# Transformer layer with routed experts on one core: unit loads in parts, first layers ahead of the gelus, near stores on ScalarE's queue

## Chip, cores and metric

One core of one Trainium2 chip. The metric is the device time of one execution in microseconds, the median of several.

## What is computed

`L0_attn_x` is 8 x 512 x 128, in f32. The layer is `x + attention(xn) + ffn(xn)`:

```python
xn = _layernorm(x, axis=-1)
# attention: 16 heads of 8, rotary on q and k, causal
scores = jnp.einsum('bhqd,bhkd->bhqk', q, k)
rel_idx = jnp.clip(pos[None, :] - pos[:, None], -MAX_REL_POS, MAX_REL_POS) + MAX_REL_POS   # 32 to either side
rel = rel_emb[rel_idx]
scores = scores + jnp.einsum('bhqd,qkd->bhqk', q, rel)
attn = jax.nn.softmax(scores, axis=-1)                      # after the causal mask
ctx = jnp.einsum('bhqk,bhkd->bhqd', attn, v)
ctx = ctx + jnp.einsum('bhqk,qkd->bhqd', attn, rel)
out = ctx.transpose(0, 2, 1, 3).reshape(B, L, MODEL_DIM) @ w_o.T
# ffn: 8 experts, the best 2 of each token
h = jax.nn.gelu(jnp.einsum('bsd,edf->ebsf', x, W1) + b1[:, None, None, :], approximate=False)
y_e = jnp.einsum('ebsf,efd->ebsd', h, W2) + b2[:, None, None, :]
y = jnp.einsum('ebsd,bse->bsd', y_e, P_norm)
```

## The kernel before

Attention runs as 16 units (a batch element and half of its heads) of 24 steps. In a step TensorE makes a block of scores of 32 queries of 4 by 1 or 2 heads in PSUM (three buffers `S`), VectorE takes the row maxima, ScalarE the exponentials and row sums into one of two buffers `P`, and VectorE transposes them for the products with the values. A unit has four quarters of query blocks, which end with steps 4, 8, 16 and 24; at the end of each the near probabilities (a window of 64 keys) are stored to `near_d` in two transfers, and after the fourth a skewed load brings them back as `band` for the relative part. ScalarE may write a buffer `P` again only when its earlier stores have landed. Tokens are routed to experts on the chip, scattered by GpSimd to `xg_d`, and worked through in 18 bursts of four blocks (71 blocks) placed among the steps; the outputs are gathered and mixed in at the end (`XC`). One list of items, `schedule()`, sets the order of every engine, and SyncE issues nearly all direct transfers in that order, with the waits of each in front of it.

Of the kernel before, what the change touches and what calls it, by code (L numbers as in the profile page):

```python
# [8 lines left out]
C = 32  # L9
# [24 lines left out]
FFN_AT, FFN_STEP = 3 * NK + 6, 13  # L34
# [16 lines left out]
def projections(b):  # L51
    return [f"{n}{b}" for n in ("k", "ks", "q", "qs", "v")] + ([("LX", b + 1)] if b < B - 1 else []) + [f"qr{NI * b + i}" for i in range(NI)]


def schedule():

    its, side, held = [], [], []

    def step():
        if held:  # L60
            its.append(("D", held.pop()))
        if side:
            x = side.pop(0)
            if isinstance(x, tuple):
                its.append(x)
            elif x:
                its.append(("M", x))
                held.append(x)

    def flush():  # L70
        while side or held:
            step()

    def both(*names):
        its.extend([y for n in names for y in (("M", n), ("D", n))])

    def gate(c):
        its.extend([("L", c), ("M", f"xT{c}"), ("D", f"xT{c}"), ("GT", c)])

    def burst(q):  # L80
        blocks = range(4 * q, min(4 * q + 4, NBLK))
        if held:
            its.append(("D", held.pop()))
        its.append(("FR", q))
        for n in blocks:
            its.append(("M", f"h{n}"))
            if n > 4 * q:
                its.append(("M", f"y{n - 1}"))
            its.append(("D", f"h{n}"))
            if n > 4 * q:  # L90
                its.append(("D", f"y{n - 1}"))
                if n - 1 + NW < NBLK:
                    its.append(("FL", n - 1 + NW))
        if q + 1 < NQ:
            both(f"fT{q + 1}")
            if q + 2 < NQ:
                its.append(("FX", q + 2))
        its.extend([("M", f"y{blocks[-1]}"), ("D", f"y{blocks[-1]}")])
        if blocks[-1] + NW < NBLK:
            its.append(("FL", blocks[-1] + NW))  # L100

    gate(0)
    both("k0", "ks0")
    its.append(("L", 1))
    both("q0", "qs0")
    its.append(("L", 2))
    its.append(("M", "v0"))
    its.append(("D", "v0"))
    both("qr0", "qr1", "qr2", "qr3")
    its.extend([("LS", 0), ("VZ", 0), ("VZ", 1)])  # L110
    for c in range(1, B):
        its.extend(([("L", c)] if c > 2 else []) + [("M", f"xT{c}"), ("D", f"xT{c}"), ("GT", c)])
    its.extend([("LS", 1), ("LX", 1), ("Z",)])
    route = {1: 0, 3: 1, 5: 2, 7: 3, 9: 4, 11: 5}
    bursts = {FFN_AT + FFN_STEP * q: q for q in range(NQ)}
    last = NK * U
    for p in range(last + LT + 2):
        u, k = divmod(p, NK)
        if p < last:
            its.append(("S", u, k))  # L120
            for Q in range(4):
                if k == ENDS[Q] - 1:
                    its.append(("NS", u, Q))
        if LT <= p < last + LT:
            its.append(("T", *divmod(p - LT, NK)))
        if p > LT:
            u_, k_ = divmod(p - LT - 1, NK)
            if k_ + 1 in ENDS:
                its.append(("PV", u_, ENDS.index(k_ + 1)))
        if p >= last:  # L130
            continue
        if k == 0 and 0 < u < U - 1:
            its.append(("LS", u + 1))
        if k == 3 and u:
            its.append(("RS", u - 1))
        if k == 5 and 0 < u < U - 1:
            its.append(("VZ", u + 1))
        if k == 4 and u % 2 == 0:
            if u:
                side.append(("XB", u // 2 - 1))  # L140
            if u < U - 2:
                side.extend(projections(u // 2 + 1))
        if k == 9 and u:
            its.append(("BD", u - 1))
        if k == 10 and u:
            its.extend([("RV", u - 1), ("M", f"rs{u - 1}"), ("D", f"rs{u - 1}")])
        if k == 12 and u and u % 2 == 0:
            side.extend([f"o{u // 2 - 1}"])
        if p in route:
            if route[p] == 3:  # L150
                both("tot0")
            its.append(("RT", route[p]))
        if 12 <= p < 44:
            its.append(("SC", p - 12))
        if p == 60:
            its.extend([("FX", 0)] + [("FL", i) for i in range(NW)])
            both("fT0")
            its.append(("FX", 1))
        if p in bursts:
            burst(bursts[p])  # L160
        if p > NK * 13 + 4 and (p - NK * 13) % 10 == 5 and (p - NK * 13) // 10 < B - 2:
            its.append(("XC", (p - NK * 13) // 10))
        step()
    flush()
    its.extend([("XC", B - 2), ("XB", B - 1), ("XC", B - 1), ("RS", U - 1), ("BD", U - 1), ("RV", U - 1)])
    both(f"rs{U - 1}", f"o{B - 1}")
    return its


def layer_kernel(nc, x, wq, wqs, wk, wks, wv, wo, cos_t, sin_t, rel_q, rel_q0, rel_v, rel_v0, rel_0,  # L170
# [10 lines left out]
    with ctx:  # L181
# [113 lines left out]
        nchain, rs_ready, cx_free = sem("nchain"), sem("rs_ready"), sem("cx_free")  # L295
# [39 lines left out]
        def _(sp):  # L335
# [41 lines left out]
            def load_unit(u):  # L377
                b, hb = divmod(u, 2)
                i = u % SLOTS
                after(sp, s_filled, NK * (u - 1))  # L380
                sp.wait_ge(parts_out[1], 16 * (b + 1))
                src = part_q[b % 2].rearrange("r d (a h g) t -> (r d) a h g t", a=A, h=2)[:, :, hb].rearrange("p a g t -> p a (g t)")
                row = qst[i][:, :, :]
                for s in range(PARTS):
                    dst = bass.AP(row.tensor, row.offset + s * 2 * A * L, [[PARTS * 2 * A * L, 24], [1, 2 * A * L]])
                    sp.dma_start(dst, src).then_inc(stacks_in[i], 16)
                sp.wait_ge(parts_out[0], 48 * (b + 1))
                src = part_k[b % 2].rearrange("d s (a h g) t -> (d s) a h g t", a=A, h=2)[:, :, hb].rearrange("p a g t -> p a (g t)")
                for r in range(PARTS):
                    sp.dma_start(kst[i][24 * r:24 * r + 24], src).then_inc(stacks_in[i], 16)  # L390
                sp.wait_ge(bias_out, 32 * (b + 1))
                for a in range(A):
                    sp.dma_start(bias_s[u % 2][C * a:C * a + C].rearrange("p w g -> p (w g)"), bias_rows(u % 2, a)).then_inc(bias_in[u % 2], 16)

            for x_ in items:
                if x_[0] == "LX":
                    b = x_[1]
                    sp.wait_ge(xnT_out[b], 16)
                    sp.wait_ge(vT_ready, b)
# [10 lines left out]
                elif x_[0] == "D":  # L410
# [4 lines left out]
                    elif head == "ks":  # L415
                        store_parts(n, 0)
                    elif head == "qs":
                        store_parts(n, 1)
                    elif head == "qr" and n % NI == NI - 1:
                        store_bias(n // NI)  # L420
# [6 lines left out]
                    elif head == "y" and (n % 4 == 3 or n == NBLK - 1):  # L427
                        q = n // 4
                        sp.wait_ge(y_ready, n + 1)
                        sp.dma_start(y_d.rearrange("(q i p) d -> q p i d", i=4, p=128)[q], y_s).then_inc(y_out, 16)  # L430
                elif x_[0] == "LS":
                    load_unit(x_[1])
# [6 lines left out]
                elif x_[0] == "NS":  # L439
                    u, Q = x_[1:]  # L440
                    w, pitch = WQ[Q % 2], JG * WIN + R
                    sp.wait_ge(s_exped, NK * u + ENDS[Q])
                    if Q == 0:
                        after(sp, band_in, 64 * (u - 1))
                    if u == 0 and Q == 0:
                        sp.wait_ge(pool_set, 2)
                    p_, n_ = P[Q % 2][:, :], near_d[u % 2]
                    for g in range(2):
                        src = bass.AP(p_.tensor, p_.offset + g * w + 4 * Q * C, [[C + 8 * w, 128], [2 * w + C, 4], [1, WIN]])
                        dst = bass.AP(n_.tensor, n_.offset + (8 * Q + g) * WIN, [[pitch, 128], [2 * WIN, 4], [1, WIN]])  # L450
                        sp.dma_start(dst, src).then_inc(near_out[Q % 2], 16)
# [99 lines left out]
        def _(act):  # L551
            act.wait_ge(consts, 16 * len(loads))
            for x_ in items:
                if x_[0] == "D":
# [3 lines left out]
                    if head in ("xT", "v", "qr", "h"):  # L558
# [8 lines left out]
                    elif head == "v":  # L567
                        after(act, vt_done, n)
                        nc.scalar.activation(vT_s[:, :], m[:, :], ACT.Identity, bias=rel0_s[:, 0:1]).then_inc(vT_ready, 1)
                        act.wait_ge(vT_ready, n + 1)  # L570
                        act.sem_inc(drained(name), 1)  # L571
# [11 lines left out]
                    elif head == "h":  # L583
                        act.wait_ge(w1_in[n % NW], 16 * (n // NW + 1))
                        after(act, y_ready, n - 1)
# [8 lines left out]
                elif x_[0] == "S":  # L594
# [18 lines left out]
        def _(dve):  # L613
# [165 lines left out]
            for x_ in items:  # L779
# [4 lines left out]
                elif x_[0] == "D":  # L784
# [15 lines left out]
                    elif head == "rs":  # L800
                        wait_filled(dve, name)
                        dve.wait_ge(rv_done, n + 1)
                        dve.wait_ge(pv_done, 4 * (n + 1))
                        after(dve, z_ready, n // 2)
                        nc.vector.tensor_copy(cn_s[n % 2][:, :], bank(name)[:, :]).then_inc(drained(name), 1)  # L805
                        dve.wait_ge(drained(name), turns[name] // NM + 1)
# [263 lines left out]
```

## Time and profile before

| | |
|---|---|
| time, median of 3 | 1069.59 us (1068.93 to 1077.88) |
| profiled execution | 1072.33 us, span 1070.5 us |
| busy: TensorE, VectorE, ScalarE, GpSimd | 659.1, 530.7, 435.4, 327.4 us |
| granted TensorE clock, mean | 0.794 |
| exponentials, L608 | 512, 246.1 us, mean 486 ns |
| transfers, mean | 134 GB/s |

The time is that of an execution; the span is that of its records. Busy time sums an engine's instructions without waits or the issuing of transfers. In the rows, PE is TensorE's matmul, PEld its weight load, DVE VectorE, ACT ScalarE, POOL GpSimd, SPq SyncE's instruction queue, and L608 line 608.

### The profile page before, as it was taken

To read this page: it belongs to the slowest core of one execution; us is meant where nothing else is said; L and a number is where in the kernel's file an instruction comes from. 1 tells how busy PE (TensorE), PEld (TensorE's weight loads), DVE (VectorE), ACT (ScalarE), POOL (GpSimd) and SP (SyncE) were. 2 spreads that over 40 slices of the span, in tenths; PEclk is the share of its full clock that TensorE was granted. 3 is DMA by queue.
4 is the path that set the end of the run, shared out by engine and by line. 5 is a ranking of instruction groups with operands and counts; after the bars stand their busy time and mean duration, and the time that the engine had idled before them with its cause. 6 is when DMAs were issued, how large, how long until landed. Compare 5 with 4: busy or idle time off the path is not lost. (4 is left out here: it accounts for less than half of the span.)

```text
span 1070.5 us, 25537 instructions
## 1 busy us (share of the span) xinstructions
PE 659.1 (62%) x10380; PEld 479.7 (45%) x10380; DVE 530.7 (50%) x1215; ACT 435.4 (41%) x1394; POOL 327.4 (31%) x321
## 2 busy tenths in 40 slices
PE   3546655247784774868777776887388672516551
PEld 1433423025553653737565565666265451314330
DVE  2447764136551653455445555455455362627553
ACT  0221532115563544545456355556355351314330
POOL 2604577440123221141212421251011415224402
PEclk9658878568897997788968889799879885758766
DMA  7585471584756465564937557484724546273531
GB/s 227 130 213 200 122 174 54 144 203 122 158 112 143 131 150 124 119 145 131 181 103 125 148 149 173 104 201 142 149 80 99 127 109 150 63 143 101 112 58 49
DMA packets 206532, 143.61 MB, mean 134 GB/s; under 512 B 142992, under 2 KB 181008, under 8 KB 204112
## 3 DMA queue, kind: packets, MB, share of 16 engines
q1 hardware_dynamic: 196640, 110.17, 44.0%
q0 software_dynamic: 9776, 31.81, 10.6%
q8 instruction: 83, 1.36, 0.5%
q14 instruction: 33, 0.27, 0.1%
HBM read 90.82 MB, written 53.28 MB: 135 GB/s over the span
## 5 line engine op out<-in xcount | busy, mean ns | idle before, releaser
L608 ACT ACTIVATE P<-S,nmax 128x160 f32<-128x160 f32 (+15 forms) x512 | 246.1, 486 | 480.7 <-DVE nmax L738 193.8
L934 PE MATMUL S<-kst,qst 72*32 72x32 bf16 (+15 forms) x2048 | 155.1, 316 | 160.2 <-ACT P L608 157.4
L759 DVE STREAM_TRANSPOSE PT<-P 128x320 f32<-128x320 f32 (+11 forms) x384 | 206.8, 539 | 74.1 <-ACT P L608 74.1
L942 PE MATMUL S<-bias_s,id_s 128*32 128x64 f32 (+1 forms) x3072 | 192.9, 327 | 0.0
L934 PEld LDWEIGHTS S<-kst,qst 72*32 72x32 bf16 x2048 | 65.1, 105 | 252.4 <-ACT P L608 208.5
L538 POOL DMA_INDIRECT ffn<-in_w1x,widx x71 | 67.6, 952 | 339.2 <-DVE ffn L819 334.4
L738 DVE TENSOR_REDUCE nmax<-S 128x1 f32<-128x288 f32 (+7 forms) x256 | 140.2, 548 | 52.9 <-PE S L942 50.7
L957 PE MATMUL CX<-PT,vz 128*32 128x128 f32 (+3 forms) x2560 | 108.6, 330 | 82.3 <-DVE PT L759 82.3
L957 PEld LDWEIGHTS CX<-PT,vz 128*32 128x32 f32 x2560 | 93.5, 143 | 108.6 <-DVE PT L759 104.1
L915 PE MATMUL M<-w_s,ffn 128*128 x568 | 90.5, 310 | 79.4 <-ACT ffn L587 39.0
L915 PEld LDWEIGHTS M<-w_s,ffn 128*128 128x128 f32 x568 | 80.5, 219 | 87.0 <-issue 87.0
L942 PEld LDWEIGHTS S<-bias_s,id_s 128*32 128x32 f32 x3072 | 111.4, 123 | 11.9 <-issue 2.9
L819 DVE TENSOR_TENSOR ffn<-M,ffn 128x128 f32<-128x128 f32 x71 | 20.7, 292 | 175.7 <-PE M L915 175.7
L587 ACT ACTIVATE ffn<-M,ffn 128x128 f32<-128x128 f32 x284 | 80.9, 368 | 54.2 <-PE M L912 50.3
L608 ACT ACTIVATION_READ_ACCUMULATOR P<-S,nmax 128x1 f32 x512 | 100.9, 197 | 0.0
L547 POOL DMA_INDIRECT ffn<-y_d,slot_i x64 | 62.0, 970 | 101.8 <-DVE ffn L850 86.8
L741 DVE TENSOR_REDUCE nmax<-S 128x2 f32<-128x64 f32 (+7 forms) x128 | 55.5, 434 | 69.8 <-PE S L942 69.5
L912 PE MATMUL M<-ffn 128*128 128x128 f32 x568 | 89.0, 315 | 1.6 <-ACTq L571 1.2
L912 PEld LDWEIGHTS M<-ffn 128*128 128x128 f32 x568 | 83.1, 228 | 6.4 <-issue 6.4
L531 POOL DMA_INDIRECT xg_d<-w_s,slot_i x64 | 61.6, 962 | 26.9 <-issue 19.1
L523 POOL TENSOR_TENSOR vz<-v_s,head_s 128x1024 f32<-128x1024 f32 x16 | 30.3, 1894 | 125.9 <-PE CX L957 124.0
L488 POOL TENSOR_TENSOR rot<-rot_a,rot_b 128x512 f32<-128x512 f32 x16 | 20.3, 1267 | 114.2 <-DVEq L653 114.2
(122 smaller groups left out, 626.2 us busy)
## 6 DMA issues: line engine op xcount, KB each, us to landing
bias_s<-bias_d SPq DMA_DIRECT2D x64, 264.0 KB, 8.6
near_d<-P SPq DMA_DIRECT2D x128, 128.0 KB
qst<-part_q SPq DMA_DIRECT2D x48, 192.0 KB
kst<-part_k SPq DMA_DIRECT2D x48, 192.0 KB
bias_d<-qr_s SPq DMA_DIRECT2D x16, 528.0 KB
band<-near_d SPq DMA_DIRECT2D x64, 128.0 KB
xg_d<-band SPq DMA_DIRECT2D x9, 512.0 KB, 12.4
ffn<-xg_d SPq DMA_DIRECT2D x18, 256.0 KB, 5.1
```

The source lines that it names most:

```text
L531: nc.gpsimd.indirect_dma_start(out=xg_d, out_offset=bass.IndirectOffsetOnAxis(ap=slot_i[:, k, t:t + 1], axis=0), in_=xn_all[:, t, :], in_o ...
L538: nc.gpsimd.indirect_dma_start(out=w1s[blk % NW][:, :], out_offset=None, in_=w1x, in_offset=bass.IndirectOffsetOnAxis(ap=widx[:, blk:blk + ...
L547: nc.gpsimd.indirect_dma_start(out=gat[k][:, t, :], out_offset=None, in_=y_d, in_offset=bass.IndirectOffsetOnAxis(ap=slot_i[:, k, NI * b + ...
L587: nc.scalar.activation(hT[n % 2][:, f, :], m[:, 128 * f:128 * f + 128], ACT.Gelu, bias=w1s[n % NW][:, F + f:F + f + 1]).then_inc(gelu_done, 1)
L608: ins = nc.scalar.activation(P[Q % 2][:, base:base + n], S[s % NS][:, 256 * o:256 * o + n], ACT.Exp, bias=nmax[:, s % NS, g:g + 1], accum_ ...
L738: nc.vector.tensor_reduce(nmax[:, s % NS, gs_[0]:gs_[0] + 1], S[s % NS][:, 0:n], axis=AX.X, op=ALU.max, negate=True).then_inc(s_reduced, 1)
L759: nc.vector.transpose(dst, src).then_inc(t_done, 1)
L912: last = mm(part(f), w1s[n % NW][:, 128 * f:128 * f + 128], xgT[n // 4 % 2][:, 128 * (n % 4):128 * (n % 4) + 128], start=True, stop=True)
L915: last = mm(part(0), hT[n % 2][:, f, :], w2_s[:, bass.ds(regs["w"][n % 4] + D * f, D)], start=(f == 0), stop=(f == FC - 1))
L934: mm(m[C * a:C * a + C, 256 * o:256 * o + n], qst[i][0:KS, 2 * a + g, C * j:C * j + C], kst[i][0:KS, 2 * a + g, 0:n], start=(o == 0), stop ...
L942: last = mm(dst, id_s[:, C * a:C * a + C], near, start=False, stop=True, skip_group_check=True)
L957: last = mm(CX[hb][r0:r0 + C, 128 * Q + lo:128 * Q + 128], vz[u % 2][:, kb, g, :], PT[Q % 2][:, g, kb, lo:128], start=(Q == 0 and kb < 2), ...
```

## The change

The load of a unit (`LS`) is split in three items (q stacks, k stacks, bias), issued at steps 8, 10 and 14 of the unit before; the stores of the k parts, q parts and bias become items of their own (`SK`, `SQ`, `SB`) at fixed distances from the projections, which are spread differently. A burst starts with three first layers (`h`), then come a step's scores, and only then gelus and second layers (`y`); the exponentials of that step (`E`) are put behind the burst. Bursts come every 11 steps (13 before), products with values one step later, the next token load (`FX`) six steps after the burst, and the mixing of the outputs (`XC`) every 12 steps inside the loop, its last two no longer behind it. The two near stores of a quarter are issued by ScalarE on its own queue. The copy of the broadcast row sums (`rs`) goes from VectorE to ScalarE.

```diff
-FFN_AT, FFN_STEP = 3 * NK + 6, 13
+LV = 3
+FFN_AT, FFN_STEP = 3 * NK + 6, 11
+XC_AT, XC_STEP = 12 * NK + 6, 12
@@ projections
-    return [f"{n}{b}" for n in ("k", "ks", "q", "qs", "v")] + ([("LX", b + 1)] if b < B - 1 else []) + [f"qr{NI * b + i}" for i in range(NI)]
+    names = [f"k{b}", f"ks{b}", f"v{b}", None, None, None, f"q{b}", f"qs{b}"] + ([("LX", b + 1)] if b < B - 1 else []) + [None, None]
+    return names + [f"qr{NI * b + i}" for i in range(NI)]
@@ schedule
-    def burst(q):
-        blocks = range(4 * q, min(4 * q + 4, NBLK))
+    def burst_start(q):
         if held:
             its.append(("D", held.pop()))
         its.append(("FR", q))
-        for n in blocks:
-            its.append(("M", f"h{n}"))
-            if n > 4 * q:
-                its.append(("M", f"y{n - 1}"))
-            its.append(("D", f"h{n}"))
-            if n > 4 * q:
-                its.append(("D", f"y{n - 1}"))
...
+        its.extend([("M", f"h{n}") for n in range(4 * q, min(4 * q + 3, NBLK))])
+
+    def burst(q):
+        n = 4 * q
+        order = [("D", "h", 0), ("M", "y", 0), ("D", "h", 1), ("M", "h", 3), ("D", "h", 2), ("M", "y", 1), ("D", "y", 0), ("D", "h", 3),
+                 ("M", "y", 2), ("D", "y", 1), ("M", "fT", 1), ("M", "y", 3), ("D", "fT", 1), ("D", "y", 2), ("D", "y", 3)]
...
-    for p in range(last + LT + 2):
+    late = []
+    for p in range(last + LT + LV + 1):
         u, k = divmod(p, NK)
+        if p in bursts:
+            burst_start(bursts[p])
         if p < last:
             its.append(("S", u, k))
-            for Q in range(4):
-                if k == ENDS[Q] - 1:
-                    its.append(("NS", u, Q))
+            late.append(("E", u, k))
+        if p - 1 in bursts:
+            burst(bursts[p - 1])
+        if p not in bursts:
+            its.extend(late)
+            for x, u_, k_ in late:
+                for Q in range(4):
+                    if k_ == ENDS[Q] - 1:
+                        its.append(("NS", u_, Q))
+            late = []
...
-        if k == 0 and 0 < u < U - 1:
-            its.append(("LS", u + 1))
-        if k == 3 and u:
+        if u and k in (8, 10, 14) and u < U - 1:
+            its.append(("LS", 3 * (u + 1) + (8, 10, 14).index(k)))
+        if k == 6 and u:
             its.append(("RS", u - 1))
-        if k == 5 and 0 < u < U - 1:
+        if k == 7 and 0 < u < U - 1:
             its.append(("VZ", u + 1))
...
+                due.extend([(p + 8, ("SK", b)), (p + 18, ("SQ", b)), (p + 20, ("SB", b))])
...
-        if p in bursts:
-            burst(bursts[p])
-        if p > NK * 13 + 4 and (p - NK * 13) % 10 == 5 and (p - NK * 13) // 10 < B - 2:
-            its.append(("XC", (p - NK * 13) // 10))
-        step()
-    flush()
-    its.extend([("XC", B - 2), ("XB", B - 1), ("XC", B - 1), ("RS", U - 1), ("BD", U - 1), ("RV", U - 1)])
+        if p - 6 in bursts and bursts[p - 6] + 2 < NQ:
+            its.append(("FX", bursts[p - 6] + 2))
+        if p >= XC_AT and (p - XC_AT) % XC_STEP == 0 and (p - XC_AT) // XC_STEP < B:
+            b = (p - XC_AT) // XC_STEP
+            its.extend(([("XB", b)] if b == B - 1 else []) + [("XC", b)])
+        if p not in bursts:
+            step()
+    its.extend([("RS", U - 1), ("BD", U - 1), ("RV", U - 1)])
@@ sync, NS (the two stores leave it; the band loads of quarter 3 stay)
-                    sp.wait_ge(s_exped, NK * u + ENDS[Q])
-                    if Q == 0:
-                        after(sp, band_in, 64 * (u - 1))
...
-                        sp.dma_start(dst, src).then_inc(near_out[Q % 2], 16)
@@ scalar
-                        after(act, y_ready, n - 1)
+                        if n > 1:
+                            wait_filled(act, f"y{n - 2}")
...
+                elif x_[0] == "NS":
+                    u, Q = x_[1:]
+                    w, pitch = WQ[Q % 2], JG * WIN + R
+                    act.wait_ge(s_exped, NK * u + ENDS[Q])
+                    if Q == 0:
+                        after(act, band_in, 64 * (u - 1))
...
+                    for g in range(2):
...
+                        nc.scalar.dma_start(dst, src).then_inc(near_out[Q % 2], 16)
+                elif x_[0] == "E":
```

## Rows read from the trace of the kernel before

**Rows 1.** Waits, whole span: engine line waited for: us in total, times, longest.

```profile
PEld S L934 <- ACT P L608: 208.5, 145, 29.1
...
ACT P L608 <- DMA near_d<-P: 144.1, 12, 31.1
```

**Rows 2.** Waits of SyncE's queue; then timeline (start us, us, instruction) near the end.

```profile
SPq L438 <- DVE ffn L811: 166.0, 15, 18.5
...
SPq L363 <- POOL q_part_s L497: 49.9, 7, 9.7
SPq L404 <- DMA xg_d<-w_s,slot_i: 37.8, 1, 37.8
...
1000.26 5.85 SPq L451 DMA_DIRECT2D near_d<-P  x4
...
1037.59 2.12 SPq L460 DMA_DIRECT2D band<-near_d  x3
```

**Rows 3.** Waits of the bursts, whole span; then timeline at the end.

```profile
ACT ffn L587 <- PE M L912: 50.3, 36, 2.7
...
PE M L915 <- ACT ffn L587: 39.0, 6, 14.1
...
1060.41 1.08 PE L965 MATMUL CX<-bandT,relv_s 128*32 128x256 f32 x8 [21.42 <-DVE bandT L777]
```

More of the change, by code:

```diff
@@ L51, in projections @@
 def projections(b):
-    return [f"{n}{b}" for n in ("k", "ks", "q", "qs", "v")] + ([("LX", b + 1)] if b < B - 1 else []) + [f"qr{NI * b + i}" for i in range(NI)]
+    names = [f"k{b}", f"ks{b}", f"v{b}", None, None, None, f"q{b}", f"qs{b}"] + ([("LX", b + 1)] if b < B - 1 else []) + [None, None]
+    return names + [f"qr{NI * b + i}" for i in range(NI)]
 def schedule():
-    its, side, held = [], [], []
+    its, side, held, due = [], [], [], []
     def step():
@@ L68, in step @@
                 held.append(x)
-    def flush():
-        while side or held:
-            step()
     def both(*names):
         its.extend([y for n in names for y in (("M", n), ("D", n))])
-    def gate(c):
-        its.extend([("L", c), ("M", f"xT{c}"), ("D", f"xT{c}"), ("GT", c)])
-    def burst(q):
-        blocks = range(4 * q, min(4 * q + 4, NBLK))
+    def burst_start(q):
         if held:
@@ L84, in burst @@
         its.append(("FR", q))
-        for n in blocks:
-            its.append(("M", f"h{n}"))
-            if n > 4 * q:
-                its.append(("M", f"y{n - 1}"))
-            its.append(("D", f"h{n}"))
-            if n > 4 * q:
-                its.append(("D", f"y{n - 1}"))
[L92 to L102, printed above, removed]
+        its.extend([("M", f"h{n}") for n in range(4 * q, min(4 * q + 3, NBLK))])
[3 more added lines that the diff above has]
+                 ("M", "y", 2), ("D", "y", 1), ("M", "fT", 1), ("M", "y", 3), ("D", "fT", 1), ("D", "y", 2), ("D", "y", 3)]
+        for what, head, i in order:
+            if head == "fT":
+                if q + 1 < NQ:
+                    its.append((what, f"fT{q + 1}"))
+            elif n + i < NBLK:
+                its.append((what, f"{head}{n + i}"))
+                if what == "D" and head == "y" and n + i + NW < NBLK:
+                    its.append(("FL", n + i + NW))
@@ L103, in schedule @@
+    its.extend([("L", 0), ("M", "xT0"), ("D", "xT0"), ("GT", 0)])
     both("k0", "ks0")
+    its.append(("SK", 0))
     its.append(("L", 1))
     both("q0", "qs0")
+    its.append(("SQ", 0))
     its.append(("L", 2))
-    its.append(("M", "v0"))
-    its.append(("D", "v0"))
+    both("v0")
     both("qr0", "qr1", "qr2", "qr3")
-    its.extend([("LS", 0), ("VZ", 0), ("VZ", 1)])
+    its.extend([("SB", 0), ("LS", 0), ("LS", 1), ("LS", 2), ("VZ", 0), ("VZ", 1)])
     for c in range(1, B):
         its.extend(([("L", c)] if c > 2 else []) + [("M", f"xT{c}"), ("D", f"xT{c}"), ("GT", c)])
-    its.extend([("LS", 1), ("LX", 1), ("Z",)])
+    its.extend([("LS", 3), ("LS", 4), ("LS", 5), ("LX", 1), ("Z",)])
@@ L114, in schedule @@
     route = {1: 0, 3: 1, 5: 2, 7: 3, 9: 4, 11: 5}
-    bursts = {FFN_AT + FFN_STEP * q: q for q in range(NQ)}
+    bursts = {}
+    for q in range(NQ):
+        p = FFN_AT + FFN_STEP * q
+        bursts[p + (p % NK == 10)] = q
     last = NK * U
-    for p in range(last + LT + 2):
+    late = []
+    for p in range(last + LT + LV + 1):
         u, k = divmod(p, NK)
+        if p in bursts:
+            burst_start(bursts[p])
         if p < last:
             its.append(("S", u, k))
-            for Q in range(4):
-                if k == ENDS[Q] - 1:
-                    its.append(("NS", u, Q))
+            late.append(("E", u, k))
[8 more added lines that the diff above has]
+            late = []
@@ L124, in schedule @@
         if LT <= p < last + LT:
             its.append(("T", *divmod(p - LT, NK)))
-        if p > LT:
-            u_, k_ = divmod(p - LT - 1, NK)
+        if p >= LT + LV:
+            u_, k_ = divmod(p - LT - LV, NK)
             if k_ + 1 in ENDS:
                 its.append(("PV", u_, ENDS.index(k_ + 1)))
+        for at, x in [d for d in due if d[0] == p]:
+            its.append(x)
         if p >= last:
             continue
-        if k == 0 and 0 < u < U - 1:
-            its.append(("LS", u + 1))
@@ L134, in schedule @@
-        if k == 3 and u:
+        if u and k in (8, 10, 14) and u < U - 1:
+            its.append(("LS", 3 * (u + 1) + (8, 10, 14).index(k)))
+        if k == 6 and u:
             its.append(("RS", u - 1))
-        if k == 5 and 0 < u < U - 1:
+        if k == 7 and 0 < u < U - 1:
             its.append(("VZ", u + 1))
         if k == 4 and u % 2 == 0:
+            b = u // 2 + 1
             if u:
-                side.append(("XB", u // 2 - 1))
-            if u < U - 2:
-                side.extend(projections(u // 2 + 1))
+                side.append(("XB", b - 2))
+            if b < B:
+                side.extend(projections(b))
+                due.extend([(p + 8, ("SK", b)), (p + 18, ("SQ", b)), (p + 20, ("SB", b))])
@@ L158, in schedule @@
             its.append(("FX", 1))
-        if p in bursts:
-            burst(bursts[p])
-        if p > NK * 13 + 4 and (p - NK * 13) % 10 == 5 and (p - NK * 13) // 10 < B - 2:
-            its.append(("XC", (p - NK * 13) // 10))
-        step()
-    flush()
-    its.extend([("XC", B - 2), ("XB", B - 1), ("XC", B - 1), ("RS", U - 1), ("BD", U - 1), ("RV", U - 1)])
+        if p - 6 in bursts and bursts[p - 6] + 2 < NQ:
[6 more added lines that the diff above has]
+    its.extend([("RS", U - 1), ("BD", U - 1), ("RV", U - 1)])
     both(f"rs{U - 1}", f"o{B - 1}")
@@ L294, in layer_kernel @@
         near_out, band_in, bandT_ready, rv_done = [sem(f"near_out{i}") for i in range(2)], sem("band_in"), sem("bandT_ready"), sem("rv_done")
-        nchain, rs_ready, cx_free = sem("nchain"), sem("rs_ready"), sem("cx_free")
+        nchain, rs_ready, rb_ready, cx_free = sem("nchain"), sem("rs_ready"), sem("rb_ready"), sem("cx_free")
         xb_in, gat_in, z_ready, zchain, out_done = sem("xb_in"), sem("gat_in"), sem("z_ready"), sem("zchain"), sem("out_done")
@@ L375, in store_bias, with load_unit @@
                     sp.dma_start(skew, qr_s[:, hb].rearrange("p r g -> p (r g)")).then_inc(bias_out, 16)
-            def load_unit(u):
+            def load_unit(u, what):
                 b, hb = divmod(u, 2)
@@ L380, in load_unit @@
                 after(sp, s_filled, NK * (u - 1))
[L381 to L393, printed above, removed]
+                if what == 0:
+                    sp.wait_ge(parts_out[1], 16 * (b + 1))
+                    src = part_q[b % 2].rearrange("r d (a h g) t -> (r d) a h g t", a=A, h=2)[:, :, hb].rearrange("p a g t -> p a (g t)")
+                    row = qst[i][:, :, :]
+                    for s in range(PARTS):
+                        dst = bass.AP(row.tensor, row.offset + s * 2 * A * L, [[PARTS * 2 * A * L, 24], [1, 2 * A * L]])
+                        sp.dma_start(dst, src).then_inc(stacks_in[i], 16)
+                elif what == 1:
+                    sp.wait_ge(parts_out[0], 48 * (b + 1))
+                    src = part_k[b % 2].rearrange("d s (a h g) t -> (d s) a h g t", a=A, h=2)[:, :, hb].rearrange("p a g t -> p a (g t)")
+                    for r in range(PARTS):
+                        sp.dma_start(kst[i][24 * r:24 * r + 24], src).then_inc(stacks_in[i], 16)
+                else:
+                    sp.wait_ge(bias_out, 32 * (b + 1))
+                    for a in range(A):
+                        sp.dma_start(bias_s[u % 2][C * a:C * a + C].rearrange("p w g -> p (w g)"), bias_rows(u % 2, a)).then_inc(bias_in[u % 2], 16)
             for x_ in items:
@@ L398, in _ @@
                     sp.wait_ge(xnT_out[b], 16)
+                    n = turns[f"qs{b - 1}"]
+                    sp.wait_ge(m_filled[n % NM], n // NM + 1)
                     sp.wait_ge(vT_ready, b)
@@ L414, in _ @@
                         sp.dma_start(xnT_d[n], stage[n]).then_inc(xnT_out[n], 16)
[L415 to L420, printed above, removed]
                     elif head == "o":
@@ L430, in _ @@
                         sp.dma_start(y_d.rearrange("(q i p) d -> q p i d", i=4, p=128)[q], y_s).then_inc(y_out, 16)
+                elif x_[0] == "SK":
+                    store_parts(x_[1], 0)
+                elif x_[0] == "SQ":
+                    store_parts(x_[1], 1)
+                elif x_[0] == "SB":
+                    store_bias(x_[1])
                 elif x_[0] == "LS":
-                    load_unit(x_[1])
+                    load_unit(*divmod(x_[1], 3))
                 elif x_[0] == "FX":
@@ L440, in _ @@
                     u, Q = x_[1:]
-                    w, pitch = WQ[Q % 2], JG * WIN + R
-                    sp.wait_ge(s_exped, NK * u + ENDS[Q])
-                    if Q == 0:
-                        after(sp, band_in, 64 * (u - 1))
[L445 to L450, printed above, removed]
-                        sp.dma_start(dst, src).then_inc(near_out[Q % 2], 16)
+                    n_, pitch = near_d[u % 2], JG * WIN + R
                     if Q == 3:
@@ L557, in _ @@
                     m = bank(name)
-                    if head in ("xT", "v", "qr", "h"):
+                    if head in ("xT", "v", "qr", "h", "rs"):
                         wait_filled(act, name)
@@ L570, in _ @@
                         act.wait_ge(vT_ready, n + 1)
+                        act.sem_inc(drained(name), 1)
+                    elif head == "rs":
+                        after(act, z_ready, n // 2)
+                        nc.scalar.activation(cn_s[n % 2][:, :], m[:, :], ACT.Copy).then_inc(rb_ready, 1)
+                        act.wait_ge(rb_ready, n + 1)
                         act.sem_inc(drained(name), 1)
@@ L593, in _ @@
                     nc.scalar.activation(temp(1, NT, E), temp(0, NT, E), ACT.Exp).then_inc(gate_exp, 1)
-                elif x_[0] == "S":
+                elif x_[0] == "NS":
[4 more added lines that the diff above has]
+                        after(act, band_in, 64 * (u - 1))
+                    if u == 0 and Q == 0:
+                        act.wait_ge(pool_set, 2)
+                    p_, n_ = P[Q % 2][:, :], near_d[u % 2]
+                    for g in range(2):
+                        src = bass.AP(p_.tensor, p_.offset + g * w + 4 * Q * C, [[C + 8 * w, 128], [2 * w + C, 4], [1, WIN]])
+                        dst = bass.AP(n_.tensor, n_.offset + (8 * Q + g) * WIN, [[pitch, 128], [2 * WIN, 4], [1, WIN]])
+                        nc.scalar.dma_start(dst, src).then_inc(near_out[Q % 2], 16)
+                elif x_[0] == "E":
                     u, k = x_[1:]
@@ L800, in _ @@
                     elif head == "rs":
-                        wait_filled(dve, name)
+                        dve.wait_ge(rb_ready, n + 1)
                         dve.wait_ge(rv_done, n + 1)
                         dve.wait_ge(pv_done, 4 * (n + 1))
-                        after(dve, z_ready, n // 2)
-                        nc.vector.tensor_copy(cn_s[n % 2][:, :], bank(name)[:, :]).then_inc(drained(name), 1)
-                        dve.wait_ge(drained(name), turns[name] // NM + 1)
                         nc.vector.tensor_tensor(cn_s[n % 2][:, :], CX[n % 2][:, :], cn_s[n % 2][:, :], ALU.mult).then_inc(cx_free, 1)
```

## The prediction

> Where the change acts, the softmax steps are held less by any engine's work than by ScalarE being stopped. It is busy for 435.4 us, yet it waits 144.1 us, in 12 waits, for stores of near probabilities to free a probability buffer, and TensorE's scores wait for it in turn [rows 1]. These stores stand on SyncE's in-order queue behind other waits: 166.0 us for the copy of transposed tokens before the next token load, 49.9 us for q parts, 37.8 us for the scatters [rows 2]. ScalarE issuing the stores itself breaks that chain. The scatter wait stays on SyncE and can still delay band and unit loads, so I count 105 of the 144 us back.
>
> With first layers issued ahead of the gelus and scores between, the burst's hand-overs shrink: ScalarE waits 50.3 us for first layers, TensorE 39.0 us for gelus [rows 3]; I count 30 us of the two, which overlap in part. At the end the mixing of the last outputs moves inside the unit loop: TensorE stands 21.42 us before the last band product, mostly for a gather and the band transpose [rows 3]; I count 12 us.
>
> Against this, ScalarE gets 128 issues. Three band issues fill 2.12 us of SyncE and four near issues 5.85 us, the latter perhaps with a wait inside [rows 2], so 0.7 us each is my estimate, 90 us in all, plus a wait for its own last exponential. In steps without a burst ScalarE is nearly full, so I count 50 us of it on the path. The sum is 1069.6 - 105 - 30 - 12 + 50 = 973 us.
>
> The strongest way to the other side: an issue costs ScalarE the 1.46 us that four in 5.85 us would give, 187 us all on the path, while the scatters, late unit loads and slow gathers keep half of the waits; with 72 us returned from the stores and 30 from the rest the kernel would take 1155 us.
>
> I predict 973 us, 925 to 1035 us, with chances of 0.88 for faster by over 1%, 0.05 within 1% and 0.07 slower.

## The result and the profile after

The kernel after takes 953.9 us (median of four, 951.22 to 963.95), the kernel before beside it 1072.4 us: a ratio of 0.891 (95% interval 0.883 to 0.899), 118.5 us less. The ratios leave out runs in a slower state of the chip, here the longest of the four of two experiments below, while the medians keep all four. The profiled execution took 953.31 us with a span of 951.5 us and a mean granted TensorE clock of 0.813 (0.794 before).

ScalarE's waits for the row maxima in the kernel before, over the whole span (engine line waited for: us in total, times, longest):

```profile
ACT P L608 <- DVE nmax L738: 193.8, 205, 9.2
ACT P L608 <- DVE nmax L741: 137.3, 60, 24.7
```

The same view of the kernel after, with the lines that answer to [rows 1] and [rows 3]:

```profile
ACT P L634 <- DVE nmax L764: 208.4, 170, 23.4
PEld S L957 <- ACT P L634: 165.4, 147, 9.0
...
PE S L957 <- ACT P L634: 116.5, 105, 8.8
ACT P L634 <- DVE nmax L767: 91.8, 58, 9.2
...
PE CX L988 <- DVE bandT L803: 80.5, 15, 37.6
...
ACT ffn L600 <- PE M L938: 44.0, 35, 3.0
...
PE M L938 <- ACTq L603: 27.1, 25, 4.2
...
ACT P L634 <- DMA near_d<-P: 15.9, 5, 5.0
...
ACT ffn L600 <- PE M L935: 0.4, 2, 0.2
```

ScalarE's waits for near stores fell from 144.1 to 15.9 us. In the bursts (line 935 makes the first layers, line 938 the second), ScalarE's waits for first layers went from 50.3 us to 0.4 us. In their place its gelus wait 44.0 us for the second layers of two blocks earlier, whose input buffer they write again. TensorE's waits for gelus ahead of second layers went from 39.0 to 27.1 us. Two lines stand out. The waits for the row maxima fell only from 331.1 us (193.8 + 137.3) to 300.2 us (208.4 + 91.8). And the product with the transposed band now makes TensorE wait 80.5 us in 15 waits, where it waited 22.2 us in 6 before.

SyncE's queue in the kernel after, as in [rows 2]:

```profile
SPq L441 <- DVE ffn L842: 223.4, 18, 27.4
SPq L328 <- DMA near_d<-P: 144.2, 14, 25.3
...
SPq L421 <- DMA xg_d<-w_s,slot_i: 55.9, 1, 55.9
```

SyncE no longer issues the near stores, but it still waits for them to land: 144.2 us here, 37.6 us before. And the near stores themselves, on ScalarE's queue (line engine operation, count: ns min/median/max of an issue, first and last start):

```profile
L619 ACTq DMA_DIRECT2D near_d<-P x128: 366/494/1737, 68.8 to 932.1; - x128
```

A median issue is 494 ns, so 128 of them are about 63 us of ScalarE; summed in the trace they are 67.6 us.

Last, TensorE's waits ahead of the products with the values, over the whole span, in the kernel before and then in the kernel after. Section "The change" calls these products one step later; in the code they move by two, from three steps behind their last scores to five.

```profile
PE CX L957 <- DVE PT L759: 82.3, 56, 7.5
```

```profile
PE CX L980 <- DVE PT L785: 3.7, 1, 3.7
```

TensorE stood 82.3 us, in 56 of the 64 products, until VectorE had transposed the last probabilities; after, 3.7 us.

### The profile page after: what moved, and what is told of

It reads as the page before. It is cut to its first block and busy times, and to the rows that moved or that the text cites. A ratio compares the mean times of both kernels' runs of the same rounds, so it can differ in the third digit from the quotient of the medians.

```text
span 951.5 us, 25582 instructions
## 1 busy us (share of the span) xinstructions
PE 641.9 (67%) x10380; PEld 459.4 (48%) x10380; DVE 524.5 (55%) x1199; ACT 442.5 (47%) x1410; POOL 327.3 (34%) x321
## 3 DMA queue, kind: packets, MB, share of 16 engines
q1 hardware_dynamic: 129056, 93.39, 40.4%
## 5 line engine op out<-in xcount | busy, mean ns | idle before, releaser
L634 ACT ACTIVATE P<-S,nmax 128x160 f32<-128x160 f32 (+15 forms) x512 | 245.7, 486 | 352.5 <-DVE nmax L764 208.4
L957 PE MATMUL S<-kst,qst 72*32 72x32 bf16 (+15 forms) x2048 | 151.5, 317 | 118.1 <-ACT P L634 116.5
L957 PEld LDWEIGHTS S<-kst,qst 72*32 72x32 bf16 x2048 | 57.3, 102 | 222.5 <-ACT P L634 165.4
L545 POOL DMA_INDIRECT ffn<-in_w1x,widx x71 | 67.6, 952 | 272.6 <-DVE ffn L842 265.0
L965 PEld LDWEIGHTS S<-bias_s,id_s 128*32 128x32 f32 x3072 | 107.1, 124 | 17.7 <-issue 7.8
L938 PE MATMUL M<-w_s,ffn 128*128 x568 | 80.0, 292 | 27.1 <-ACTq L603 27.1
L980 PE MATMUL CX<-PT,vz 128*32 128x128 f32 (+3 forms) x2560 | 94.9, 299 | 4.8 <-DVE PT L785 3.7
L980 PEld LDWEIGHTS CX<-PT,vz 128*32 128x32 f32 x2560 | 89.0, 132 | 9.7 <-DVE PT L785 4.2
L938 PEld LDWEIGHTS M<-w_s,ffn 128*128 128x128 f32 x568 | 71.7, 201 | 36.4 <-issue 36.1
L935 PE MATMUL M<-ffn 128*128 128x128 f32 x568 | 80.5, 301 | 1.8 <-DVE rot_a L673 1.1
L935 PEld LDWEIGHTS M<-ffn 128*128 128x128 f32 x568 | 75.4, 213 | 8.8 <-issue 8.5
L988 PE MATMUL CX<-bandT,relv_s 128*32 128x256 f32 x128 | 16.4, 604 | 80.5 <-DVE bandT L803 80.5
```

The costliest lines, as they stand in the source:

```text
L545: nc.gpsimd.indirect_dma_start(out=w1s[blk % NW][:, :], out_offset=None, in_=w1x, in_offset=bass.IndirectOffsetOnAxis(ap=widx[:, blk:blk + ...
L634: ins = nc.scalar.activation(P[Q % 2][:, base:base + n], S[s % NS][:, 256 * o:256 * o + n], ACT.Exp, bias=nmax[:, s % NS, g:g + 1], accum_ ...
L935: last = mm(part(f), w1s[n % NW][:, 128 * f:128 * f + 128], xgT[n // 4 % 2][:, 128 * (n % 4):128 * (n % 4) + 128], start=True, stop=True)
L938: last = mm(part(0), hT[n % 2][:, f, :], w2_s[:, bass.ds(regs["w"][n % 4] + D * f, D)], start=(f == 0), stop=(f == FC - 1))
L957: mm(m[C * a:C * a + C, 256 * o:256 * o + n], qst[i][0:KS, 2 * a + g, C * j:C * j + C], kst[i][0:KS, 2 * a + g, 0:n], start=(o == 0), stop ...
L965: last = mm(dst, id_s[:, C * a:C * a + C], near, start=False, stop=True, skip_group_check=True)
```

## The kernel before, looked at again: what held the near stores

SyncE mostly stood ready for the near stores: the longest line of its waits in the kernel before is the one for their exponentials, in front of 39 of the 64 quarters.

```profile
SPq L451 <- ACT P L608: 209.6, 39, 12.0
```

It was late at the start of a unit. SyncE's queue in the kernel before, one boundary of two units (start us, us, instruction):

```profile
384.42 1.06 SPq L451 DMA_DIRECT2D near_d<-P  x2
388.49 3.49 SPq L460 DMA_DIRECT2D band<-near_d  x4
392.07 2.43 SPq L386 DMA_DIRECT2D qst<-part_q  x3
394.54 2.36 SPq L390 DMA_DIRECT2D kst<-part_k  x3
396.95 3.33 SPq L393 DMA_DIRECT2D bias_s<-bias_d  x4
400.39 3.46 SPq L451 DMA_DIRECT2D near_d<-P  x4
```

and ScalarE's next wait for a near store:

```profile
409.91 0.50 ACT L608 ACTIVATE P<-S,nmax 128x288 f32<-128x288 f32 x1 [15.15 <-DMA near_d<-P]
```

The unit's first row maxima were taken at 384.08 us, and the exponentials of its fourth step, which quarter 0's store waits for, were done at 389.5 us. Between the last store of one unit and the first two of the next stand four band loads, which first wait for that last store to land, and the ten issues of a unit load, 8.3 us almost without a gap. The stores of quarters 0 and 1 then leave together (x4), and the exponential of the ninth step (288 keys) waits 15.15 us until quarter 0's has landed. From 283 us on all nine waits of this kind stand at a 128x288 exponential. The three ahead of that, before and around the scatters, are 12.1, 31.1 and 16.6 us.

The ten issues are not all of the delay. The store was issued at 400.39 us, 10.9 us after its exponentials, and the exponential behind it began only at 409.91 us. The issues of near stores took long themselves: 24 of the 128 took over 1 us, 68.0 us together, one of them, at 328.6 us and soon behind a unit load, 6.55 us. With the unit loads moved (below), 7 took over 1 us, 15.5 us together. So the load held the stores by its place in the queue and perhaps also by its transfers, which were still under way; no run separates the two, and moving the load takes away both.

## Experiments

All times are medians of four beside the kernel before on the same chip. That took 1072.9 us beside the first four runs, 1074.1 us beside the next two and 1073.8 us beside the last two. Three theories went in: A, the stores' place on SyncE is the main cause; B, the burst order and the mixing inside the loop are; C, the unit loads' place ahead of the first store is. Line numbers differ between the kernels. In the code, `...` marks lines left out, and the comments are put in here.

### stores_alone

```diff
...
-                        sp.dma_start(dst, src).then_inc(near_out[Q % 2], 16)    # sync, NS
...
+                        nc.scalar.dma_start(dst, src).then_inc(near_out[Q % 2], 16)    # scalar, NS, right after its exponential
```

> The kernel before with one change: the two near stores of a quarter are issued by ScalarE on its own queue, at the same place of the order. If the stores' place on SyncE is the main cause (theory A), the 144 us of ScalarE's waits for near stores fall below 30 us and the time falls by 50 to 90 us, to 980 to 1020 us. If the burst order and the mixing inside the loop made most of the gain (theory B), the time falls by less than 30 us, to above 1040 us, as the waits come back as waits for loads and bands that still stand on SyncE.

Measured: 1026.2 us, ratio 0.954 (0.948 to 0.960), 47 us less. The profiled execution is the longest of its four (1036.6 us), and shows these waits:

```profile
ACT P L598 <- DVE nmax L741: 249.3, 185, 31.6
...
ACT P L598 <- DVE nmax L744: 134.2, 58, 23.4
...
ACT P L598 <- DMA near_d<-P: 19.3, 4, 8.9
```

The store waits fell by 125 us, as theory A said, but the time by less than half of that, just short of A's range: the waits for maxima rose by 52 us (331.1 to 383.5), and the issues take 64.9 us of ScalarE, summed in the trace.

### after_stores_sp

```diff
...
-                        nc.scalar.dma_start(dst, src).then_inc(near_out[Q % 2], 16)
...
+                        sp.dma_start(dst, src).then_inc(near_out[Q % 2], 16)    # the kernel after, NS back on sync with its waits
```

> The kernel after with the near stores given back to SyncE, at the same place of the order. Theory A: over half of the gain is lost, the time is above 1015 us and ScalarE waits 60 us or more for near stores again. If moving the unit loads away from the first quarter's store was enough by itself (theory C), the time stays within 25 us of the 954 us of the kernel after and ScalarE waits less than 40 us for stores. Theory B expects the same small loss.

Measured: 943.3 us, ratio 0.880 (0.873 to 0.886). This is no slower than the kernel after; its median is 10.6 us below it, while the two intervals (0.883 to 0.899 there) just touch. In time, theory A falls and C and B hold. The waits, which also show what is traded:

```profile
ACT P L631 <- DVE nmax L761: 185.9, 205, 11.3
...
ACT P L631 <- DVE nmax L764: 90.6, 51, 10.3
ACT P L631 <- DMA near_d<-P: 65.5, 9, 44.4
...
PE CX L985 <- DVE bandT L800: 42.9, 15, 5.2
```

ScalarE waits 65.5 us for stores again, more than theory C's 40 us and as much as theory A said. 44.4 us of it are one wait, in the stretch of the scatters, around 200 us; the other eight sum to 21.1 us. The waits for maxima are 23.7 us lower than in the kernel after (276.5 against 300.2), and those for the transposed band 37.6 us lower. Both differences lie in the same stretch: there the kernel after has one wait of 23.4 us for maxima and one of 37.6 us for the band. Outside it the waits for the band are alike, 42.9 us in 14 waits in the kernel after.

### loads_alone

```diff
...
-        if k == 0 and 0 < u < U - 1:
-            its.append(("LS", u + 1))
+        if u and k in (8, 10, 14) and u < U - 1:
+            its.append(("LS", 3 * (u + 1) + (8, 10, 14).index(k)))    # q stacks, k stacks, bias
```

> The kernel before with one change: the load of a unit is issued in three parts at steps 8, 10 and 14 of the unit before, where it was one block of ten transfers at step 0, right ahead of the first quarter's near store. Theory C: the stores of quarter 0 are then issued before step 8 and the waits at the first exponential of 288 keys (7 of them, 66.6 us, from 300 to 840 us) shrink to under 20 us; the time falls by 40 to 80 us, to 990 to 1030 us. Theory A: SyncE's other waits (166 us for the token load) hold the stores as before, and the time falls by less than 25 us.

Measured: 1018.0 us, ratio 0.947 (0.942 to 0.952), 55 us less, with the stores on SyncE. Here too the profiled execution is the longest of its four (1027.9 us).

```profile
ACT P L611 <- DMA near_d<-P: 45.0, 4, 40.2
...
SPq L441 <- DVE ffn L814: 141.6, 17, 14.3
```

144.1 us in 12 waits became 45.0 us in 4, of which one is 40.2 us, at the scatters. The recurring waits are gone, as theory C said: the other three sum to 4.8 us. SyncE still waits 141.6 us for the copies of transposed tokens, so those were not what held the stores.

### bursts_alone

```diff
-            its.append(("M", f"h{n}"))    # one block after the other: h, y of the block before, gelu
...
+        its.extend([("M", f"h{n}") for n in range(4 * q, min(4 * q + 3, NBLK))])    # then S; gelus and y; then E
```

> The kernel before with the burst's new order alone: three first layers, a step's scores, then gelus and second layers, with that step's exponentials behind them; near stores and unit loads on SyncE as before, a burst every 13 steps. Theory B: the time falls by 40 us or more, to below 1030 us. Theories A and C: it falls by less than 25 us, since the waits for near stores (144 us) stay and the hand-overs inside a burst are a part only of the 50.3 us and 39.0 us of the rows.

Measured: 1044.2 us, ratio 0.972 (0.968 to 0.977), 29 us less: between the theories' bounds. As in the whole change, the edit also lets the first gelus of a block wait for TensorE's second layers, where they waited for VectorE's sums, and puts a burst that would fall on step 10 of a unit one step later; these were not tried apart.

```profile
ACT P L620 <- DMA near_d<-P: 156.1, 12, 30.1
...
DVE ffn L831 <- PE M L927: 69.6, 31, 15.8
...
ACT ffn L599 <- PE M L927: 50.0, 34, 8.0
...
ACT ffn L599 <- PE M L924: 5.1, 4, 2.4
```

The store waits stay (156.1 us), so this gain has another source than that of the loads. ScalarE's waits for first layers (line 924) fell from 50.3 to 5.1 us, but in their place the gelus wait 50.0 us for second layers (line 927). What fell most is VectorE's wait for second layers, 175.7 us in 71 waits before and 69.6 us here; its waits for transposed tokens and for scores rose by 27 and 29 us. ScalarE's waits for row maxima fell by 30 us (331.1 to 300.9).

### load_one_piece_late

```diff
...
-        if k == 0 and 0 < u < U - 1:
+        if k == 8 and 0 < u < U - 1:
             its.append(("LS", u + 1))    # all ten transfers in one block
```

> The kernel before with one change: the load of a unit stays one block of ten transfers, issued at step 8 of the unit before, where it stood at step 0. In three parts at steps 8, 10 and 14 it gave 55 us. If what counts is that the block no longer stands ahead of the first quarter's near store (place), this run gains nearly the same, 1010 to 1030 us, and ScalarE's waits for near stores fall to 45 to 70 us. If the gaps between the parts count, since ten issues in one block take about 8 us of SyncE (2.43 + 2.36 + 3.33 us in the kernel before) and hold back the second quarter's store or the token loads instead, it gains less than 30 us and stays above 1043 us.

Measured: 1035.0 us, ratio 0.965 (0.959 to 0.971), 39 us less, between the two bounds of time (1030 and 1043 us).

```profile
ACT P L608 <- DMA near_d<-P: 44.3, 4, 40.2
```

The store waits fall as far as with three parts (44.3 and 45.0 us), so for them the place decides. The parts bring 17 us more (the intervals of the two ratios don't meet), by something else than the near stores' waits; which wait it is was not settled.

### loads_bursts_pace

```diff
...
-FFN_AT, FFN_STEP = 3 * NK + 6, 13
+FFN_AT, FFN_STEP = 3 * NK + 6, 11
+XC_AT, XC_STEP = 12 * NK + 6, 12    # XC 0 to 7 inside the loop; with the two edits above
```

> The kernel before with three parts of the change: unit loads in three parts, the burst's new order, and the pace (a burst every 11 steps, the mixing of the outputs every 12 steps inside the loop). Near stores stay on SyncE; projections, the stores of parts, and the copy of the row sums stay as before. Loads alone gave 55 us and the burst order alone 29 us. If the pace is worth nothing, the sum is 1073 - 55 - 29 = 989 us. If the pace gives the rest of what the whole change gives with its stores on SyncE (943 us), the time is 940 to 960 us; what lies between is then the share of the small parts.

Measured: 992.5 us, ratio 0.924 (0.918 to 0.930), 82 us less. Loads and burst order alone multiply to 0.947 x 0.972 = 0.921: the two add up, and the pace with the mixing inside the loop gives nothing that shows. The trace still has

```profile
PE CX L974 <- DVE PT L776: 63.0, 51, 5.3
```

### values_late_alone

```diff
+LV = 3
...
-        if p > LT:
-            u_, k_ = divmod(p - LT - 1, NK)
+        if p >= LT + LV:
+            u_, k_ = divmod(p - LT - LV, NK)
```

> The kernel before with one change: the products with the values are issued two steps later, five steps behind their last scores. TensorE's wait for the transposes ahead of them (82.3 us, 56 times) falls under 10 us. If that wait was on the path (theory V), the time falls by 25 us or more, to below 1048 us. If the store waits hide it as long as they are there, or if it only moves to the scores' wait for the exponentials (theory P), the time falls by less than 15 us.

Measured: 1047.3 us, ratio 0.973 (0.966 to 0.980), 26 us less, just inside theory V's bound.

```profile
ACT P L609 <- DMA near_d<-P: 186.8, 16, 36.0
PE S L935 <- ACT P L609: 180.3, 122, 32.5
...
PE CX L966 <- DVE bandT L778: 68.0, 15, 21.7
...
PE CX L958 <- DVE PT L760: 3.7, 1, 3.7
```

The wait for the transposes fell from 82.3 to 3.7 us. Much of that moved on TensorE itself: its wait for the transposed band rose by 45.8 us (22.2 to 68.0) and that of the scores for the exponentials by 22.9 us. On ScalarE the wait for near stores rose by 42.7 us, and those for row maxima fell by 66.0 us (331.1 to 265.1). Waits of different engines overlap, so they don't add up to the time. The recurring waits for the band, 42.9 us in the whole change without the longest one, come with the later products: they are 5.7 us in 4 waits with loads, burst order and pace changed, and 44.6 us in 15 when the later products are added.

### loads_bursts_pace_values

The edit of loads_bursts_pace and that of values_late_alone together.

> The kernel with loads, burst order and pace changed (992 us), plus the products with the values two steps later. Theory V: TensorE's 63.0 us of waits for the transposes fall under 10 us and the time comes to 945 to 965 us, so that little is left for the projections and the stores of parts. Theory P (the spread projections and the separate stores of parts make the rest): the time stays above 978 us.

Measured: 969.2 us, ratio 0.901 (0.894 to 0.907), 105 us less than the kernel before and 23 us less than without the late products. This lies between the bounds of both theories.

```profile
PE CX L975 <- DVE PT L777: 3.5, 1, 3.5
```

The products two steps later are worth about half of the 49 us that had been left. The other half, 969.2 to 943.3 us, is what the small parts give together: projections spread and their stores as items of their own, the token load six steps behind the burst, the row sums and the masked values some steps later, and the copy of the row sums on ScalarE. They were not separated.

| kernel | time, us | ratio (95%) |
|---|---|---|
| stores on ScalarE alone | 1026.2 | 0.954 (0.948 to 0.960) |
| unit load in three parts, later, alone | 1018.0 | 0.947 (0.942 to 0.952) |
| unit load in one piece, later, alone | 1035.0 | 0.965 (0.959 to 0.971) |
| burst order alone | 1044.2 | 0.972 (0.968 to 0.977) |
| products with values later, alone | 1047.3 | 0.973 (0.966 to 0.980) |
| loads, burst order and pace | 992.5 | 0.924 (0.918 to 0.930) |
| the same and later products | 969.2 | 0.901 (0.894 to 0.907) |
| whole change, stores on SyncE | 943.3 | 0.880 (0.873 to 0.886) |
| whole change | 953.9 | 0.891 (0.883 to 0.899) |

## Why the total was near and the account behind it wrong

The prediction gave 973 us with a range of 925 to 1035 us; 953.9 us were measured. The direction and the range held. The account that led there did not: it gave most of the gain to the part that, on top of the rest of the change, gives none.

**The main cause.** The 118 us come from the order of the items, and not from the queue that issues the near stores. The whole change with its near stores given back to SyncE took 943.3 us against 953.9 us with them on ScalarE and 1072.9 us before. The largest single part is the unit load: issued in three parts at steps 8, 10 and 14 of the unit before, where it was one block at that unit's start, it alone brought the kernel to 1018.0 us, 55 us less. The new order inside a burst alone gave 29 us (1044.2 us), and the products with the values two steps later gave 26 us alone (1047.3 us) and 23 us on top of the moved loads, the new burst order and the new pace (a burst every 11 steps, the mixing of outputs every 12 steps inside the loop). Those parts together reach 969.2 us; the small parts left, which were not separated, are worth 26 us with the stores on SyncE.

**The step that failed: 105 of the 144 us of store waits, credited to ScalarE issuing its own stores.** The wait was read rightly from the profile (144.1 us in 12 waits) and did go, to 15.9 us. But it had a second remedy in the same change, which the prediction didn't price. It put the hold-up down to waits of SyncE's queue, 166.0 us for the copy of transposed tokens first of all. With unit loads moved and nothing else, SyncE still waited 141.6 us for those copies, while the store waits fell to 45.0 us, 40.2 us of them one wait at the scatters. The longest line of that queue's waits in the kernel before, 209.6 us, was even for the exponentials: SyncE stood ready in front of 39 of the 64 quarters. What had held the stores is seen in the timeline of the queue rather than in its list of waits: four band loads that wait for the last store to land, and then ten issues of the unit load, 8.3 us in one block, right ahead of the first quarter's store. Issues are not waits, so this block appears in no line of the wait list. Moving the load as one piece to step 8 brought the store waits to 44.3 us just as three parts did; the place is what removes them. Whether the load's issues or its transfers still under way held the stores more was not separated: 24 of the 128 near issues took over 1 us before, and 7 with the loads moved. The split itself gave 17 us more (1035.0 to 1018.0 us), by a cause left open.

**The same term was also too large.** With the stores moved and nothing else, the waits fell by 125 us and the time by 47 us, to 1026.2 us. The waits for row maxima rose by 52 us, and the issues took 64.9 us of ScalarE, summed in the trace. That a wait taken from one engine of the ring (scores, maxima, exponentials, transposes) is returned only down to the next wait of the ring fits these numbers; it was not shown step by step.

**The cost of the issues, 50 us on the path.** The estimate was 0.7 us for one and 90 us for all; measured is a median of 494 ns, and 67.6 us for all 128. It also took ScalarE to be nearly full in steps without a burst; it was busy for 6.84 of the 11 us from 384 to 395 us, which has no burst. How much of the issues lies on the path was not isolated. With the stores on ScalarE the whole change's median is 10.6 us higher than with them on SyncE (the intervals just touch), so there the move costs at least about what it saves. What it saves is little: of the 49.6 us of store waits (65.5 to 15.9 us) most belong to one wait of 44.4 us around 200 us, where the scatters hold the unit in either kernel; with the stores on ScalarE the same stretch has a wait of 23.4 us for maxima and one of 37.6 us of TensorE for the transposed band. The other store waits are 21.1 us with the stores on SyncE. On this point the page "DMA: Bandwidth & Descriptors" of the Trainium skill, section "Issuing engines are not separate DMA queues", says that starting transfers from several engines "will only save the time on the sequencer it takes to initiate the DMA". This case's runs agree once the items stood in a better order: the second queue saved nothing (953.9 against 943.3 us). In the old order the same move alone gave 47 us, as the stores then left the queue in which they stood behind the unit load.

**Bursts, 30 us.** Right in size: the new order alone, with the looser wait of the gelus that belongs to it, gave 29 us. The wait named for it went, but another took its place: with the new order alone ScalarE waited 5.1 us for first layers (50.3 us before) and 50.0 us for second layers, whose input buffer the gelus write again, and TensorE still waited 31.8 us for gelus (39.0 us before). What fell beside them are VectorE's wait for second layers, 175.7 to 69.6 us, and ScalarE's waits for row maxima, 331.1 to 300.9 us. That the gain came that way, the maxima being taken earlier as VectorE stands less in the burst, fits these numbers and was not tested apart.

**The end, 12 us for mixing inside the loop.** Not found. Pace and mixing together, on top of the moved loads and the new burst order, gave 992.5 us, where those two by themselves multiply to a ratio of 0.921, or 989 us. TensorE did wait less before the last band product, 5.41 us against 21.42 us:

```profile
941.47 1.08 PE L988 MATMUL CX<-bandT,relv_s 128*32 128x256 f32 x8 [5.41 <-DVE bandT L803]
```

That is 16 us less of waiting at the end, and none of it shows in the time; where it went stays open.

**What was left out of the sum.** The products with the values two steps later were in the diff and had a line of their own in the page before: 82.3 us of TensorE's idle time ahead of line 957, released by the transposes. The wait fell to 3.7 us. With only this changed, 45.8 us came back as TensorE's waits for the transposed band and 42.7 us as store waits, and 26 us came off the time. The unit loads' 55 us were not in the sum either. The two omissions and the unseparated 26 us happened to make up for the 105 us that were credited to the wrong part; that the total came within 20 us is luck.

## What to carry to other kernels

When a transfer lands late, read the in-order timeline of the queue that issues it just ahead of it, and not only that queue's waits: a block of issues is invisible in a list of waits, and moving it behind the urgent transfer may cost nothing, where a second queue costs an engine that has other work. When a change has two remedies for one wait, price the wait once, and ask which remedy is left without effect. In a ring of engines that feed each other, expect only a part of a removed wait to come off the time (26 of 79 us, 47 of 125 us and 55 of 99 us here). And look for large waits whose consumer could simply be issued later, as the 82.3 us here, but check where the wait goes.

## What the runs showed of the hardware

An issue of a near store took a median of 494 ns on ScalarE's queue and 508 ns on SyncE's (in the whole change with its stores there):

```profile
L468 SPq DMA_DIRECT2D near_d<-P x128: 359/508/5967, 76.0 to 921.1; - x128
```

The medians are alike, but the longest issue was 5.97 us on SyncE and 1.74 us on ScalarE. Summed in the traces, the 128 issues were 119.8 us in the kernel before, 72.2 us with the unit loads moved, 81.5 us in the whole change with its stores on SyncE and 67.6 us with them on ScalarE. So the same issues on the same queue cost 119.8 or 72.2 us, with only the place of the unit load changed.

The bytes moved did not change with the queue (143.6 MB in both), and the packets of the two engines' direct transfers took 49.6% of the 16 transfer engines' span with one queue and 48.8% (40.4 + 8.4) with two.

The granted TensorE clock went from 0.794 in the kernel before to 0.813 in the kernel after, a mean over the span, with the same 10380 matmuls. TensorE's busy time fell from 659.1 to 641.9 us; how much of the 118 us that is was not separated.
